# Attention between two expert layers: side work dealt out over the sets of a group, and the queries and keys spilled two sets later

## The edit

"qk" of group g + 2 stands after sets 2 and 6 in place of 3 and 4, and "spill" and "stack" after set 6 in place of 4. The four transposes of the next batch's input go one to a set (7 to 10 of group 1) in place of two each in sets 8 and 9. In group 4 the output transposes, projections, gate statistics and row transposes are dealt over sets 3 to 11 in place of standing in sets 4, 5, 6, 7 and 9. The values stay where they were.

```diff
             if i == HT + LAG:
                 yield "out", g, 0
-            if nxt and i in (3, 4):
-                yield "qk", g + 2, i - 3
-            if nxt and i == 4:
+            if nxt and i in (2, 6):
+                yield "qk", g + 2, i // 4
+            if nxt and i == 6:
                 yield "spill", g + 2
                 yield "stack", g + 2
             if ahead and i == 3:
...
-    NEXT = {(1, 0): [("load",)], (1, 5): [("stats",)], (1, 6): [("norm",)], (1, 8): X[:2], (1, 9): X[2:],
+    NEXT = {(1, 0): [("load",)], (1, 5): [("stats",)], (1, 6): [("norm",)], (1, 7): X[:1], (1, 8): X[1:2], (1, 9): X[2:3], (1, 10): X[3:],
             (3, 7): VALUES[0:1], (3, 9): VALUES[1:2], (3, 11): VALUES[2:3], (4, 1): VALUES[3:]}
-    TAIL = {(4, 4): ATT, (4, 5): PROJ[:2], (4, 6): PROJ[2:] + [("send",)], (4, 7): [("gate_stats",)],
-            (4, 8): [("rows",)], (4, 9): ROW, (4, 11): [("gate",)]}
+    TAIL = {(4, 3): ATT[:2], (4, 4): ATT[2:], (4, 5): PROJ[:1], (4, 6): PROJ[1:2], (4, 7): PROJ[2:3],
+            (4, 8): PROJ[3:] + [("send",), ("gate_stats",)], (4, 9): [("rows",)], (4, 10): ROW[:2], (4, 11): ROW[2:] + [("gate",)]}
```

## The program it belongs to

```python
x = x + 0.5 * ffn(layernorm(x))        # 8 experts, each takes its 256 best tokens of 1024
x = x + attn(layernorm(x))             # below
x = x + 0.5 * ffn(layernorm(x))

def attn(x, W1, b1, Wp, bp):           # x: 4 batches x 1024 tokens x 256, 16 heads of 16
    h = x @ W1 + b1                    # q, k, v of each head
    w = einsum('bhqd,bhkd->bhqk', q, k) / sqrt(16)
    w = softmax(w * mask - (1 - mask) * 1e6)      # causal
    return einsum('bhqk,bhkd->bhqd', w, v) @ Wp + bp
```

## Baseline

| what | value |
|---|---|
| time, three runs | 1954.75 us median (1951.27 to 1963.02) |
| profiled execution | 1970.06 us, span 1968.3 us |
| TensorE matmul busy, whole span | 1643.0 us (83%) |
| VectorE / ScalarE / GpSimd busy | 1248.4 / 639.0 / 500.0 us |
| granted clock, whole span | 0.801 |
| attention, 820 to 980 us: TensorE busy, clock | 142.84 of 160 us, 0.66 |
| attention, 1140 to 1300 us: TensorE busy, clock | 138.47 of 160 us, 0.69 |
| TensorE waits, 600 to 1450 us: maxima (L1383) on VectorE's first_top_a | 14.6 us |
| projections (L1321) on first_top_a | 11.0 us |
| maxima (L1383) on VectorE's tops_a | 10.3 us |

### Profiler output for the unedited kernel

How to read it: one execution, slowest core, us unless ns; L and a number is a source line. 1 busy time by engine, 2 the same in 40 slices (tenths; PEclk the granted TensorE clock), 3 DMA queues, 4 the chain that set the end, 5 groups by cost and what they waited for, 6 DMA issues and landing times. The chain is left out here.

```text
span 1968.3 us, 31575 instructions
## 1 busy us (share of the span) xinstructions
PE 1643.0 (83%) x10976; PEld 1163.5 (59%) x10976; DVE 1248.4 (63%) x3664; ACT 639.0 (32%) x1092; POOL 500.0 (25%) x456
## 2 busy tenths in 40 slices
PE   3359999999538999889988897888883399999998
PEld 2249999999534444444435443454332389999997
DVE  6667767776347575676656775576526677676763
ACT  2123333332112444434433344434341133333331
POOL 2024444444210121001101120000110234544443
PEclk9569999999865656885677766777585599999999
DMA  5323444433332322234022422232102234433322
GB/s 193 112 68 83 90 88 89 90 78 47 67 67 45 97 54 54 55 76 116 25 53 49 126 54 54 54 75 67 32 8 82 68 79 87 87 86 87 86 45 29
DMA packets 84990, 142.87 MB, mean 73 GB/s; under 512 B 10816, under 2 KB 69056, under 8 KB 81728
## 3 DMA queue, kind: packets, MB, share of 16 engines
q1 hardware_dynamic: 60096, 106.72, 20.4%
q0 software_dynamic: 24768, 34.62, 10.6%
HBM read 94.64 MB, written 50.59 MB: 74 GB/s over the span
## 5 line engine op out<-in xcount | busy, mean ns | idle before, releaser
L1466 ACT ACTIVATE expo_a<-bankB_a 128x1024 f32<-128x1024 f32 (+3 forms) x384 | 301.8, 811 | 397.6 <-PE bankB_a L1400 395.9
L1383 PE MATMUL bankA_a<-sk_a,sq_a 48*128 48x512 f32 (+3 forms) x768 | 281.5, 539 | 89.1 <-DMA sk_a<-k_rows 47.3
L1383 PEld LDWEIGHTS bankA_a<-sk_a,sq_a 48*128 48x128 f32 x768 | 136.9, 247 | 307.7 <-DVE first_top_a L1531 95.9
L842 ACT ACTIVATE act_f<-up 128x512 f32<-128x512 f32 x256 | 152.9, 597 | 475.9 <-PE up L777 467.3
L795 PE MATMUL down<-w_hi,h_hi 128*128 128x256 f32 x1024 | 289.0, 282 | 2.8 <-DVE h_lo L906 2.8
L795 PE MATMUL down<-w_hi,h_lo 128*128 128x256 f32 x1024 | 289.7, 283 | 0.0
L795 PE MATMUL down<-w_lo,h_hi 128*128 128x256 f32 x1024 | 289.6, 283 | 0.0
L899 DVE CAST h_hi<-act_f 128x512 fp32r<-128x512 f32 x256 | 111.8, 437 | 222.9 <-ACT act_f L842 216.6
L1308 POOL TENSOR_SCALAR_AFFINE_SELECT expo_a<-expo_a 128x512 f32<-128x512 f32 x128 | 81.4, 637 | 651.8 <-ACT expo_a L1466 651.8
L1400 PE MATMUL bankB_a<-sq_a,sk_a 49*128 49x512 f32 (+3 forms) x768 | 231.5, 480 | 2.7 <-ACT expo_a L1466 2.6
L1416 PE MATMUL bankO_a<-expo_a,val_a 128*32 128x512 f32 (+3 forms) x1536 | 225.1, 669 | 0.8 <-POOL expo_a L1308 0.5
(11 more groups left out here) (171 smaller groups left out, 2395.1 us busy)
## 6 DMA issues: line engine op xcount, KB each, us to landing
w_in<-in_L_ffn_w_dram SPq DMA_DIRECT2D x32, 1024.0 KB, 6.5
sq_a<-q_rows SPq DMA_DIRECT2D x32, 256.0 KB, 5.0
sk_a<-k_rows SPq DMA_DIRECT2D x32, 256.0 KB, 7.2
table<-row_n SPq DMA_DIRECT2D x4, 1056.0 KB, 8.2
table<-row_a SPq DMA_DIRECT2D x4, 1056.0 KB, 5.4
xin<-in_L_attn_x_dram SPq DMA_DIRECT2D x4, 1024.0 KB, 9.7
xin_a<-x SPq DMA_DIRECT2D x4, 1024.0 KB, 6.8
q_rows<-qk_hi_a SPq DMA_DIRECT2D x16, 256.0 KB
```

The costliest lines, as they stand in the source:

```text
L842: up_ring.emptied(act.activation(act_f[:, j % 2, :], up[:, j % 2, :], ACT.Gelu))
L1383: pe.matmul(bankA[:, k, 0:k1 - k0], sq[rows, g % NS, h % 2, qt * P:(qt + 1) * P], sk[rows, g % NS, h % 2, k0:k1], start=True, stop=True).t ...
L1466: ringB.emptied(act.activation(ex[:, i % NX, p:G:2, 0:HALF - cols(i)], bankB[:, p, :, 0:HALF - cols(i)], ACT.Exp, scale=SCALE))
```

## Measured

The edit cost 3.2% of the run time.

The kernel after takes 2016.24 us (median of 4 runs, 2012.58 to 2021.74) beside 1953.01 us for the kernel before (1945.82 to 1963.02): a ratio of 1.0322 with a 95% interval of 1.0267 to 1.0378, so 63 us slower.

A forecast was written before the change was run, and what follows sets the result against it. It took TensorE as the attention's busiest engine, with the fixed trip to memory and back ending nearly half of the groups. It summed 1954.75 + 77 - 10 = about 2020 us, range 1990 to 2048 us.

The forecast's parts named there:

- The step that the trip's length is fixed and the end of a group is not moved: Attention: the queries' and keys' way through memory takes a fixed 25.8 us; the spill moves later, the group's end does not.
- Two sets are worth 6.8 us for a group that already waited: Waiting groups, two in each of three batches and the first of the last batch, pay the whole delay: 7 x 6.8 = 48 us.
- The opening group: The opening group of the attention was forecast to add 5 us.
- The first groups have a few us to spare, so they lose 3 us each: First group of a batch: slack of about 2 us, more in earlier batches, so 3 x 3 = 9 us lost.
- The fourth groups lose 5 us each, 15 us in all: Fourth group of three batches: spill 16 us later against a slack of 11 us, so 5 us lost, three times.
- The sum of the waits, and the time: Whole kernel: the losses in the attention's groups sum to 77 us, giving a time of about 2020 us.
- Ten us back from the dealing out, out of the waits on VectorE: Attention: dealing out side work gives back perhaps 10 us of the waits on VectorE's readers (14.6, 11.0 and 10.3 us).
- The clock may move either way after longer stops: TensorE's granted clock may rise or fall after longer stops; no size was given.
- The rival, that the spill would still land in time or the clock pay the stops back, and the kernel get faster,: Most spills land in time or a higher clock repays idle time, VectorE waits vanish: about 1930 us; faster by over 1% 0.04.

## Afterwards

### Why the prediction was right, and where its terms were off

In what follows a group is one pass of TensorE over its twelve sets, the spill is the write of the queries and keys to memory, the stack is their way back, and the trip is the time from the issue of the first write to the first product that needs the stack (L1383). The figures for the kernel before are from its second profile, where nothing else is said.

**Main cause.** The kernel became slower because the queries and keys of the group after next go to memory and back, a trip of about 26 us that has to end before TensorE can start the next group, and the change starts it two sets later. TensorE's waits for that transfer in the attention grew from 37.8 to 128.7 us, by 91 us, while the attention grew by 71 us (853.1 to 924.3). With only the queries and keys moved, and their spill with them, the kernel took 2008.2 us, beside 2016.2 us with the whole change and 1953.0 us before. Leaving out the trip (all but its first pass through the buffers, so that later groups work on old queries and keys) and nothing else brought the kernel after to 1896.6 us, with 22 us of such waits left, and the kernel before to 1894.7 us: without the trip, the order of the work that the change made costs nothing that these runs show.

**The step that the trip's length is fixed and the end of a group is not moved.** Right. Where TensorE stopped for it, the trip took 25.5 to 27.5 us before and 25.8 to 27.7 us after the change. In one group of the kernel before (first profile) the spill was issued at 969.99 us and the stopped product ran at 995.79 us; after the change the same pair stood at 1001.71 and 1028.72 us. The transfer did not get faster with less time to spare. The Trainium skill, page "DMA: Bandwidth & Descriptors", section "Rules for kernel authors", says to issue a transfer early and wait on it late. The trace agrees: with 20.5 us of work behind the spill TensorE stopped for 5.3 us, with 12.0 us for 15.0 us.

**Two sets are worth 6.8 us for a group that already waited.** Right in kind, too small. The work behind the spill shrank by 8.5 us in the group just named (20.5 to 12.0 us), and over the groups 2 and 3 of the three batches the stops grew from 1.3, 5.1, 5.6, 3.1, 5.8 and 2.5 us to 14.0, 10.4, 15.0, 11.3, 14.0 and 10.5 us, 52 us together where 41 were forecast. The opening group, the pass ahead of these, gave 7.0 us and the first group of the last batch 8.1 us, for 5 and 6.8 us.

**The first groups have a few us to spare, so they lose 3 us each.** Too small: they lost 9.3, 7.6 and 7.0 us, 24 us for a forecast of 9. The spare time was read from a profile in which TensorE ran slowly. There the three first groups had 31.6, 31.6 and 27.7 us from the spill to the first product of the next group, at a granted clock of 0.53, 0.54 and 0.69. In the second profile the last two took 26.2 us, at 0.78 and 0.87, and waited 0.35 and 0.46 us already, and after the change all three ran at 0.81. The opening group of the same kernel shows it most plainly. These are its stretches from the spill to the end of its work, in the windows view (length, then busy time with the instructions of TensorE, its weight loads, VectorE, ScalarE and GpSimd, the granted clock, the transfers' share and GB/s), the first profile first:

```profile
639.30:665.40 26.10, 25.80 (x109) 9.48 (x105) 15.26 (x39) 11.04 (x15) 2.54 (x4) 0.52 0.48 101
638.60:657.50 18.90, 16.83 (x101) 6.44 (x101) 15.06 (x39) 10.80 (x14) 2.54 (x4) 0.91 0.38 94
```

In the first TensorE was busy nearly to the end and did not stop. In the second it was done after 18.9 us and then waited 7.2 us, so that the next group started 26.3 us after the spill both times. So the spare time behind a trip of fixed length depends on the clock, and this group alone makes up 7.2 of the 9.4 us by which the waits of the two profiles differ (28.4 and 37.8 us).

**The fourth groups lose 5 us each, 15 us in all.** Wrong: they lost nothing. Their spare time was read about right: they had 36.4 to 38.5 us from the spill to the next group's first product. The loss was sized wrong. It was put at 16 us (two sets, and the transposes and one projection that now stand ahead of the spill), and it was 8.6 to 10.2 us, which left 27.8 to 28.4 us, still more than the trip. With the spill moved and the side work left in its old place these groups stopped for 0.4 to 0.6 us each, so the dealing out gave them 2 to 3 us of cover. How the rest of the difference divides is open.

**The sum of the waits, and the time.** The waits were forecast to grow by 77 us and grew by 91 us: 62 us were forecast for the eleven groups that stop, and 15 us for the fourth groups, which do not. The time came out near the forecast of 2020 us partly by luck, as the attention grew by 20 us less than its waits: TensorE's busy time was 13 us lower, for which no cause is shown, and its other idle time 6 us lower.

**Ten us back from the dealing out, out of the waits on VectorE.** Not shown in this change, and the source was wrong. Dealt out alone, with the queries and keys in their old place, the kernel took 1944.3 us beside 1950.9 us (ratio 0.9956, 0.9917 to 0.9996). On top of the moved spill the dealing out gave nothing back, 2016.2 us beside 2008.2 us without it, in runs that overlap. TensorE's waits on VectorE's readers of the banks were 19.5, 12.2 and 9.5 us with the work dealt out alone where they had been 16.4, 11.9 and 11.0 us. VectorE has the same maxima to take in either order. What did shrink in the whole change are the waits behind the two projections when they stood close together (14.3 us on qk_lo before, none among the listed waits after), and the waits on the maxima took their place, 16.4 to 27.4 us. That goes with the place of the projections: with them alone moved, the same waits are none and 23.6 us.

**The clock may move either way after longer stops.** In the kernel before 5.6 us of standing still were followed by 20 us with a granted clock of 0.58, where the 20.5 us ahead of it had 0.83. After the change 15 us were followed by 20 us at 0.64, where the 20.6 us ahead had 0.86. The lines of the windows view, the kernel before (second profile) first:

```profile
985.60:992.50 6.90, 0.77 (x7) 0.27 (x3) 0.90 (x3) 1.02 (x1) 0.63 (x1) 0.74 0.82 129
992.60:1012.60 20.00, 18.33 (x86) 9.02 (x87) 11.41 (x43) 6.70 (x10) 2.54 (x4) 0.58 0.00 1
```

The kernel after:

```profile
1013.70:1028.70 15.00, 0.00 (x0) 0.00 (x0) 0.00 (x0) 1.02 (x1) 0.00 (x0) 0.57 0.72 114
1028.80:1048.80 20.00, 18.78 (x95) 9.71 (x95) 12.22 (x44) 7.62 (x12) 2.54 (x4) 0.64 0.00 0
```

So neither a short nor a long stop is repaid by a faster clock behind it. The Trainium skill, page "TensorE: Matmul & The Clock Gate", section "Loop structure matters more than you think", says that a long wait for a transfer between matmuls lets the clock fall, and that the matmuls behind it run slow. The trace agrees as far as the 0.58 and 0.64 show it. How much of those 20 us is due to the stop is open, since stretches without one also show low clocks (0.53 over 31 us in the first profile of the kernel before, ahead of its first stop).

**The rival, that the spill would still land in time or the clock pay the stops back, and the kernel get faster,** would have needed the waits to stay near 38 us or a faster clock behind them. The waits were 128.7 us, and the clock behind a stop was lower than ahead of it.

### What to carry to other kernels

A transfer chain that is started by a step in a schedule has a deadline, so measure both its length and the work that stands between its start and its first reader, for each kind of pass, before spreading work. Find the end of a pass at the reader itself and not at a neighbouring transfer on the same queue: in the fourth group of the kernel before the two lie 1.9 us apart (1109.29 and 1111.20 us in the first profile), and after the change, in the groups that stop, that transfer is issued only behind the stack. Take the spare time from the execution with the fastest clock, since a slow one hides a wait that is already there. Where a small wait on such a chain is already in the trace, the useful move is the earlier start: two sets earlier took this kernel from 1950.9 to 1878.3 us. Look then at what the moved chain puts behind itself on its queue; here the maxima's transfer came to stand there and cost 8.6 us of waits.

### What had not been expected of the hardware

The trip cost the kernel before more than the length of its waits. Leaving it out took 61 us off the time (1955.8 to 1894.7 us, in runs that do not overlap), where the waits were 28.4 and 37.8 us in the two profiles. In the profiles the attention was 53.6 us shorter without it (853.1 to 799.5): 37.8 us of waits, 14.8 us of lower TensorE busy time for the same matmuls, and 1.0 us of other idle time. That the 14.8 us come from a higher clock without the stops (0.76 in place of 0.74) is not shown, since two profiles of the unchanged kernel lie 36 us apart in busy time. Part of it may be that a pass which runs slowly behind a trip of fixed length shows no wait, although the trip would end it no earlier at a faster clock. In the kernel after the same edit gave 111.2 us: 106.7 us of waits and 6.2 us of busy time, less 1.7 us of other idle time. Nor is it separated whether the busy time came from the stops or from the traffic of the transfers, since both went together.
